# AdaLN block on one core: the probability floor added once per batch as a bias, query and key rows regrouped straight from SBUF, gates in two steps

## The chip, the cores and the metric

The kernel runs on one core of a Trainium2 chip. A core has TensorE (PE, matrix products; PEld is its weight load), VectorE (DVE), ScalarE (ACT), GpSimd (POOL) and SyncE (SP), which issues DMAs. Each engine runs its own instructions in the order in which they were written and waits on semaphores for the others. The metric is the device time of one execution in microseconds (us), lower is better.

## The reference

It is a transformer block with adaptive layer norm, on x of 4 batches, 512 positions and 256 features: attention with 16 heads of 16, ALiBi bias and causal mask, then a mixture of 8 LoRA experts, of which each position takes two.

```python
h = _layernorm(x, axis=-1) * (1 + ca) + sa
...
scores = jnp.einsum('bhqd,bhkd->bhqk', q, k) * SCALE
scores = scores + rel[None, None] * alibi_slopes[None, :, None, None]
causal_mask = pos[None, :] > pos[:, None]
scores = jnp.where(causal_mask[None, None], -jnp.inf, scores)
attn = jnp.maximum(jax.nn.softmax(scores, axis=-1), 1e-10)
attended = jnp.einsum('bhqk,bhkd->bhqd', attn, v)
...
h1 = base1 + xf @ A1.T @ B1.T * LORA_SCALE
h3 = base3 + xf @ A3.T @ B3.T * LORA_SCALE
act = jax.nn.silu(h1) * h3
out = act @ w2.T + act @ A2.T @ B2.T * LORA_SCALE
```

What matters here: after the softmax every probability is lifted to at least 1e-10, the masked ones (future keys) too, so each query also takes 1e-10 times the sum of the values of all keys it may not see.

## The kernel before

The work is cut into 8 half batches, s = 0 to 7, of 256 queries; s = 2b is the first half of batch b and sees 256 keys, s = 2b + 1 sees 512. A half batch passes through: layer norm (`xhat1`) and transpose (`h1T`), projections (`qk`, `v`), two passes over the scores, the product with the values (`pv`), the output projection (`y`), the residual (`x1`), a second norm (`ln2`, `xhat2`), and six tiles of the experts' hidden layer (`base`, `lora0`, `lora1`, `down_t`, `down_o`).

The first pass (`p1` on PE, `max` on DVE, `exp1` on ACT) finds each row's maximum and sum, from which POOL makes the logarithm (`log`, `lse`); SP brings it as rows into the tile QA. The second pass (`p2`, lines 1067 to 1072) gives normalised probabilities with keys on partitions, `exp2` on ACT writes them to `prob`, POOL zeroes the future ones (`mask`, line 610), DVE lifts all to 1e-10 (`floor`, line 880: one TENSOR_SCALAR over 1536 columns, and for odd s another over 2048).

`pv` (lines 1073 to 1098) takes four heads g at a time, each in 32 of the 128 columns of PE. Key blocks that the queries may not see at all have no probabilities in `prob`. Their share, 1e-10 times the sum of the values, comes from line 1097: a constant tile `floor_c` of 128 columns is multiplied with `Vsuf`, sums of value blocks that POOL makes (lines 566 and 567). For even s these are 8 products a `pv`, for odd s 4. Each fp32 product is two instructions of PE in the trace. `att` (line 716) then copies the sum from PSUM to SBUF on ACT.

The scores' products are in bf16, in three parts whose sum is the fp32 value: `hi` on ACT writes the first (line 678), `split` on DVE the other two (lines 841 to 847), all into `qk_p`. Head dimensions must then stand on the partitions: SP writes `qk_p` to a buffer in DRAM (`write`, line 498) and, when that has landed, reads it back as rows of QA and KA (`regroup`, lines 507 and 452; for s = 0 ACT issues the keys' rows). `hi` of s may run when the write of s - 1 has landed.

In the experts, `t0` and `t1` on ACT give a tanh, `g0` and `g1` on DVE two instructions each (lines 945 and 949): the first makes the gate in `sil`, the second multiplies by the other branch and gives `act1` or `act2`, which PE's `lora1`, `down_t` and POOL's `gw0`, `gw1` wait for.

The order on each engine is no loop order. `timetable()` lists each step with its engine, a cost, an aim (a due time) and what it follows; `plan()` simulates the engines with these costs and always takes, of the steps that could start first, the one with the smallest aim. The table SHIFT moves the aims by kind of step, FIRST, PACE_A and the like by stage. The result is a fixed order per engine and a PSUM bank for each step; the chip then keeps this order whatever the costs really are.

## Time and profile before

| | |
|---|---|
| median of 3 runs | 560.41 us (560.16 to 561.02) |
| the profiled execution | 560.54 us |
| its span, first to last instruction | 558.7 us |
| PE busy | 508.8 us, 91% of the span |
| DVE busy | 420.7 us, 75% |
| ACT busy | 308.5 us, 55% |
| POOL busy | 284.7 us, 51% |

The median tells what the kernel takes, the profiled execution where. The span leaves out about 1.8 us around the first and last instruction. An engine's busy time counts overlapping instructions once. Attention and experts of different half batches lie side by side from about 100 to 450 us; ahead of that is a ramp with attention alone, behind it only experts.

### The profile page before, as it was taken

How to read it: one execution, taken by the hardware profiler on the slowest of the kernel's cores; microseconds unless marked ns; L12 is line 12 of the kernel's file. 1: busy time of each engine (PE TensorE's matmuls, PEld its weight loads, DVE VectorE, ACT ScalarE, POOL GpSimd, SP SyncE). 2: the span in 40 equal slices, each digit the busy share in tenths (PEclk: the TensorE clock that was granted, in tenths of full speed). 3: DMA queues.
4: the chain of work that ended last, by engine and by line, in shares of the span. 5: the costliest groups of instructions: out<-in, count | busy, mean ns of one | idle time of the engine just before them, and what ended most of it. 6: DMA issues, size and time to landing. Idle time of an engine off the chain costs nothing.

```text
span 558.7 us, 10970 instructions
## 1 busy us (share of the span) xinstructions
PE 508.8 (91%) x3632; PEld 387.9 (69%) x3632; DVE 420.7 (75%) x1317; ACT 308.5 (55%) x932; POOL 284.7 (51%) x544
## 2 busy tenths in 40 slices
PE   3975986979999999999998899999999999999996
PEld 2742454867777776777776677766777788788883
DVE  6599688977899699799879995888874763834633
ACT  2259885239378487766885578476583521212210
POOL 8545535344466365664665347374535434434543
PEclk9975587999999999999999899999999999999999
DMA  8675900420230015024000231400000000000000
GB/s 243 170 189 105 291 18 0 117 57 1 83 90 21 2 31 142 1 63 129 3 1 3 88 103 35 139 2 2 21 3 3 1 19 1 1 20 0 8 13 20
DMA packets 29626, 31.24 MB, mean 56 GB/s; under 512 B 6017, under 2 KB 25217, under 8 KB 29569
## 3 DMA queue, kind: packets, MB, share of 16 engines
q1 hardware_dynamic: 27840, 27.59, 17.5%
q0 software_dynamic: 1440, 2.16, 1.4%
q10 hardware_dynamic: 288, 0.79, 0.6%
q8 instruction: 29, 0.48, 0.4%
q14 instruction: 29, 0.23, 0.1%
HBM read 21.81 MB, written 8.39 MB: 54 GB/s over the span
## 4 chain that ended last, share of the span: by engine, by line
PE 49%; DVE 31%; ACT 12%; issue 4%; DMA 1%; POOL 1%; SPq 1%; POOLq 0%; DVEq 0%; ACTq 0%
PE ps L1175 9%; PE ps L1162 8%; ACT ps L689 6%; PE ps L1091 5%; DVE ps L870 5%; PE ps L1195 4%; ACT prob L711 4%; PE ps L1025 4%; DVE prob L880 3%; PE ps L1187 2%; PE ps L1188 2%; PE ps L1107 2%; PE ps L1070 2%; DVE act L949 2%; DVE sil L945 2%
## 5 line engine op out<-in xcount | busy, mean ns | idle before, releaser
L689 ACT ACTIVATE ps<-ps,shift 128x256 f32<-128x256 f32 (+3 forms) x256 | 129.4, 523 | 42.8 <-DVE shift L870 42.6
L870 DVE CUSTOM_DVE_ANT_0 ps<-ps,masks 128x256 f32<-128x256 f32 (+3 forms) x256 | 118.8, 517 | 21.5 <-PE ps L1054 16.8
L711 ACT ACTIVATE prob<-ps 128x512 f32<-128x512 f32 x160 | 83.6, 626 | 11.2 <-PE ps L1070 11.1
L1175 PE MATMUL ps<-um,b 128*128 128x256 f32 x320 | 83.9, 386 | 4.0 <-DVE act L949 3.7
L1162 PE MATMUL ps<-h2T,w 128*128 128x256 f32 x352 | 84.6, 381 | 0.2
L945 DVE SCALAR_TENSOR_TENSOR sil<-sil,ps 128x256 f32<-128x256 f32 (+1 forms) x96 | 40.1, 418 | 59.4 <-ACT sil L760 34.5
L1162 PEld LDWEIGHTS ps<-h2T,w 128*128 128x128 f32 x352 | 64.9, 190 | 9.3 <-issue 0.4
L636 POOL TENSOR_TENSOR gsum<-act,pickWT 128x256 f32<-128x256 f32 (+1 forms) x48 | 38.7, 807 | 63.1 <-DVE act L949 63.1
L1175 PEld LDWEIGHTS ps<-um,b 128*128 128x128 f32 x320 | 57.5, 190 | 15.8 <-DVE act L949 4.7
L610 POOL TENSOR_SCALAR_AFFINE_SELECT prob<-prob 128x512 f32<-128x512 f32 x64 | 47.8, 767 | 39.9 <-ACT prob L711 39.9
L629 POOL TENSOR_TENSOR gw<-act,pickWT 128x256 f32<-128x256 f32 (+1 forms) x48 | 36.2, 754 | 53.8 <-DVE act L949 50.6
L1052 PE MATMUL ps<-KA,QA 102*128 102x256 bf16 (+1 forms) x256 | 51.2, 281 | 11.2 <-ACT ps L689 6.7
L880 DVE TENSOR_SCALAR prob<-prob 128x1536 f32<-128x1536 f32 (+1 forms) x48 | 54.4, 1149 | 5.5 <-POOL prob L610 5.3
L689 ACT ACTIVATION_READ_ACCUMULATOR ps<-ps,shift 128x1 f32 x256 | 57.9, 227 | 0.0
L1070 PE MATMUL ps<-QA,KA 105*128 105x256 bf16 (+1 forms) x384 | 50.7, 265 | 2.9 <-DVE act L949 1.0
L1195 PE MATMUL ps<-w,gsum 128*128 128x256 f32 x192 | 50.4, 385 | 0.5 <-POOL gsum L639 0.5
L760 ACT ACTIVATE sil<-ps 128x256 f32<-128x256 f32 (+1 forms) x48 | 18.4, 384 | 51.2 <-PE ps L1175 45.6
L1091 PE MATMUL ps<-prob,V 128*32 128x256 f32 (+1 forms) x768 | 43.2, 359 | 2.6 <-DVE prob L880 1.4
L1070 PEld LDWEIGHTS ps<-QA,KA 105*128 105x128 bf16 x384 | 32.1, 101 | 18.5 <-ACT prob L711 4.7
L754 ACT ACTIVATE sil<-ps 128x256 f32<-128x256 f32 (+1 forms) x48 | 18.9, 393 | 46.1 <-PE ps L1175 35.7
L1052 PEld LDWEIGHTS ps<-KA,QA 102*128 102x128 bf16 x256 | 23.2, 101 | 28.9 <-ACT ps L689 14.7
L949 DVE TENSOR_TENSOR act<-ps,sil 128x256 f32<-128x256 f32 (+1 forms) x96 | 40.8, 425 | 3.3
(150 smaller groups left out, 914.0 us busy)
## 6 DMA issues: line engine op xcount, KB each, us to landing
qk_scratch<-qk_p SPq DMA_DIRECT2D x32, 192.0 KB, 2.3
QA<-qk_scratch SPq DMA_DIRECT2D x96, 64.0 KB, 2.3
KA<-qk_scratch SPq DMA_DIRECT2D x14, 192.0 KB, 2.9
result<-xs SPq DMA_DIRECT2D x8, 256.0 KB, 2.2
KA<-qk_scratch SPq DMA_DIRECT2D x14, 128.0 KB, 3.0
xs<-in_x SPq DMA_DIRECT2D x1, 1536.0 KB, 8.2
w<-in_w13T SPq DMA_DIRECT2D x1, 1408.0 KB, 6.3
prob<-in_wmod POOLq DMA_DIRECT2D x1, 1024.0 KB, 10.9
```

Source lines behind the costliest of these rows:

```text
L689: last = activation(scores, scores, ACT.Exp, scale=-1.0, bias=shift[:, s % 2, h, blk % 2:blk % 2 + 1], accum_out=zsum[:, s % 2, h, blk % 2 ...
L711: activation(prob_of(s, g)[:, at * 512:(at + 1) * 512], bank_of("p2", s, i), ACT.Exp).then_inc(sem["p2_exp"], 1)
L870: last = nc.vector.tensor_tensor_reduce(out=scores, in0=scores, in1=qmask[:, S - wide:S], scale=-1.0, scalar=3.3e38, op0=ALU.add, op1=ALU. ...
L880: ts(some, some, PROB_FLOOR, None, ALU.max).then_inc(sem["floored"], 1)
L945: linked(stt(out=sil[m0:m0 + m, slot, :], in0=sil[0:m, slot, :], scalar=1.0, in1=hidden[0:m, 0:HS], op0=ALU.add, op1=ALU.mult))
L949: tt(dst[0:m, turn, :], h3, sil[m0:m0 + m, slot, :], ALU.mult).then_inc(sem[f"act{slot + 1}_ready"], 1)
L1052: last = mm(dst[:, c:c + min(seen, HS)], q, KA[0:R_NORM, keys_of(b, 0), h, 0:min(seen, HS)], start=True, stop=True)
L1070: last = mm(dst[:, c:c + wide], KA[0:R_ALL, keys_of(b, blk // 2), h, blk % 2 * P:(blk % 2 + 1) * P], QA[0:R_ALL, u, h, first % 2 * P:first ...
L1091: mm(dst[32 * c:32 * c + 32, first:HS], V[:, j, h, :], prob_of(s, g)[:, c0:c0 + HS - first], start=fresh and j == 0, stop=True, skip_group ...
L1162: mm(dst[:, j * HS:(j + 1) * HS], w13[:, k, c0 + j * P:c0 + (j + 1) * P], h2T[:, s % 2, k, :], start=j == 0 and k == 0, stop=True, skip_gr ...
L1175: last = mm(dst[:, j * HS:(j + 1) * HS], b13[:, c0 + j * P:c0 + (j + 1) * P], um[:, s % 2, 2 * slot + j, :], start=False, stop=True, skip_ ...
L1195: last = mm(dst[:, i * D:(i + 1) * D], gsum[:, turn, i * P:(i + 1) * P], w2[:, f, :], start=f == 0 and i == 0, stop=True, skip_group_check ...
```

## The change

It does three things, and the timetable is laid out anew around them.

1. **The floor.** `floor` on DVE now takes the larger of the probability and 1e-10 and subtracts 1e-10 in the same instruction (line 885 after), so masked keys give zero. What is missing is then the same for every query of a batch: 1e-10 times the sum of all its values. POOL adds up the four value blocks (`vall`, three instructions instead of two), PE multiplies once per batch with a constant tile of 2 columns (`lift`, line 1113 after, 16 products), ACT copies that to `lifts`, and `att` adds it as the bias of an ACTIVATE with Identity instead of a COPY. The products with `floor_c` in `pv` go.
2. **The rows.** The buffer in DRAM and `write` go. `regroup` copies each part of `qk_p` from SBUF to QA and KA, 6 DMAs for the queries as before and 6 for the keys instead of 3. `qk_p` is now read until the rows have landed, so `hi` of s waits for the rows of s - 1.
3. **The gates.** `g0` and `g1` are cut into `s0`, `g0`, `s1`, `g1`, which the timetable can place apart. The instructions are the same.
4. **The timetable** has new costs for these steps and new numbers in SHIFT, FIRST and PACE_A.

```diff
-    Q_DMAS = sum(many for _, many, _ in Q_RUNS)
+    PARTS_Q = [part for _, many, part in Q_RUNS for _ in range(many)]
+    PARTS_K = [part for _, many in K_RUNS for part in range(many)]
...
-        FIRST, PACE_A, FIRST_F, PACE_F, AHEAD = 23.8, (14.0, 25.2), 76.0, 9.72, 23.6
-        SHIFT = dict(down_t=11, share=10, p2=-4, h1T=8, down_o=12, lse=2, hi=-4, xhat2=-1, max=-1, pickT=5, h2=1, lora0=1, u=4, lcopy=-4, log=2, v=4, v_sb=-4, x1=-1, pick=-1, gw1=2, split=16, um1=2, lora1=-4, qk=-2, exp2=-9, h2T=4, g1=-2, t1=-4, att=-4, t0=-4, weigh=8)
+        FIRST, PACE_A, FIRST_F, PACE_F, AHEAD = 24.3, (15.0, 25.2), 76.0, 9.72, 23.6
+        SHIFT = dict(down_t=19, share=10, p2=-4, h1T=7, down_o=14, lse=-6, hi=-4, xhat2=-1, max=-1, pickT=5, h2=1, lora0=1, u=12, lcopy=-2, log=19, v=4, v_sb=-4, x1=-1, pick=-1, gw1=2, split=16, um1=2, lora1=4, qk=-2, exp2=-9, g1=-2, t1=-4, att=-6, t0=-2, weigh=4, s1=-14, lrow=-16, mask=-4, floor=1, logit=-1, regroup=-2, write=8, gw0=4, top=3, exp1=1, xhat1=4)
...
-                step("act", "hi", s, n, cost=0.75, aim=ahead + n, after=[("qk", s, n), s and ("write", s - 1, n)])
+                step("act", "hi", s, n, cost=0.75, aim=ahead + n, after=[("qk", s, n), s and ("regroup", s - 1, n), s == 1 and ("regroup_k", n)])
                 step("dve", "split", s, n, cost=1.8, aim=ahead + n, after=[("hi", s, n)], gives=("qk", s, n))
-                step("sp", "write", s, n, cost=1.1, aim=ahead + n, after=[("split", s, n), s > 1 and ("regroup", s - 2, n)], lag=5.0)
                 if s == 0:
-                    step("act", "regroup_k", n, cost=1.5, aim=ahead + n, after=[("write", s, n)], lag=3.0)
-                step("sp", "regroup", s, n, cost=3.2 if s == 0 else 4.2, aim=ahead + n, after=[("write", s, n), s > 1 and ("p2", s - 2, N2[u] * (n + 1) // 2 - 1)], lag=4.0)
+                    step("act", "regroup_k", n, cost=3.0, aim=ahead + n, after=[("split", s, n)], lag=3.0)
+                step("sp", "regroup", s, n, cost=3.0 if s == 0 else 6.0, aim=ahead + n, after=[("split", s, n), s > 1 and ("p2", s - 2, N2[u] * (n + 1) // 2 - 1)], lag=3.0)
...
-            step("pool", "vsuf", b, cost=2.5, aim=aim, after=[("v_sb", b, 0), ("v_sb", b, 1), b and ("pv", 2 * b - 1, NG - 1)])
+            step("pool", "vall", b, cost=3.9, aim=aim, after=[("v_sb", b, 0), ("v_sb", b, 1), b and ("lift", b - 1)])
+            step("pe", "lift", b, cost=0.4, aim=aim + 4, after=[("vall", b)], take=True)
+            step("act", "lifted", b, cost=0.15, aim=aim + 4, after=[("lift", b), b and ("att", 2 * b - 1, NK - 1)], gives=("lift", b))
...
-                step("dve", "g0", n, cost=0.72, aim=aim, after=[("t0", n), n >= NTURN and ("down_t", n - NTURN), n >= NTURN and ("gw1", n - NTURN)])
+                step("dve", "s0", n, cost=0.37, aim=aim, after=[("t0", n)])
+                step("dve", "g0", n, cost=0.36, aim=aim, after=[("s0", n), n >= NTURN and ("down_t", n - NTURN), n >= NTURN and ("gw1", n - NTURN)])
...
-            for row, many in K_RUNS:
-                queue.dma_start(KA[row * DH:(row + many) * DH, keys_of(s // 2, s % 2), n * HK:(n + 1) * HK, :],
-                                scratch[KT + n, s % 2, 0:many].rearrange("c (d h) q -> (c d) h q", d=DH)).then_inc(sem[f"{landed}_{n}"], 16)
+            for row, part in enumerate(PARTS_K):
+                queue.dma_start(KA[row * DH:(row + 1) * DH, keys_of(s // 2, s % 2), n * HK:(n + 1) * HK, :],
+                                qk_p[:, KT + n, part, :]).then_inc(sem[f"{landed}_{n}"], 16)
...
-                elif kind == "write":
+                elif kind == "regroup":
                     s, n = key
                     need("qk_split", 2 * s + n + 1)
-                    need(f"rows_landed_{n}", rows_landed(s - 2))
-                    for t in PAIRS[n]:
-                        sp.dma_start(scratch[t, s % 2].rearrange("c p q -> p c q"), qk_p[:, t]).then_inc(sem[f"parts_out_{n}"], 16)
-                elif kind == "regroup":
-                    s, n = key
-                    heads = slice(n * HK, (n + 1) * HK)
-                    sp.wait_ge(sem[f"parts_out_{n}"], 32 * (s + 1))
                     if s > 1:
                         need("p2_ps", nth2(s - 2, N2[s % 2] * (n + 1) // 2 - 1))
-                    for row, many, part in Q_RUNS:
-                        for i in range(many):
-                            sp.dma_start(QA[(row + i) * DH:(row + i + 1) * DH, s % 2, heads, :],
-                                         scratch[n, s % 2, part].rearrange("(d h) q -> d h q", d=DH)).then_inc(sem[f"rows_landed_{n}"], 16)
+                    for row, part in enumerate(PARTS_Q):
+                        sp.dma_start(QA[row * DH:(row + 1) * DH, s % 2, n * HK:(n + 1) * HK, :],
+                                     qk_p[:, n, part, :]).then_inc(sem[f"rows_landed_{n}"], 16)
                     if s > 0:
                         rows_of_keys(sp, s, n, "rows_landed")
...
-                elif kind == "vsuf":
+                elif kind == "vall":
                     b, = key
                     need("v_ready", 2 * b + 2)
-                    need("pv_ps", nth_pv(2 * b - 1, NG - 1))
-                    linked(tt(Vsuf[:, 1], V[:, 2], V[:, 3], ALU.add))
-                    tt(Vsuf[:, 0], V[:, 1], Vsuf[:, 1], ALU.add).then_inc(sem["vsuf_ready"], 1)
+                    need("lift_ps", b)
+                    tt(Vall[:, 0], V[:, 0], V[:, 1], ALU.add)
+                    linked(tt(Vall[:, 1], V[:, 2], V[:, 3], ALU.add))
+                    tt(Vall[:, 0], Vall[:, 0], Vall[:, 1], ALU.add).then_inc(sem["vall_ready"], 1)
...
-                    need(f"parts_out_{n}", 32 * s)
+                    need(f"rows_landed_{n}", rows_landed(s - 1))
+                    if s == 1:
+                        need(f"first_keys_landed_{n}", 16 * len(PARTS_K))
...
-                    nc.scalar.copy(att[:, k, :], bank_of("pv", s, 2 * k)[:, 0:HS]).then_inc(sem["att_ready"], 1)
+                    need("lift_ready", s // 2 + 1)
+                    activation(att[:, k, :], bank_of("pv", s, 2 * k)[:, 0:HS], ACT.Identity, bias=lifts[:, k, 0:1]).then_inc(sem["att_ready"], 1)
+                elif kind == "lifted":
+                    b, = key
+                    need("lift_ps", b + 1)
+                    need("att_ready", octet(2 * b - 1, NK - 1))
+                    nc.scalar.copy(lifts[:].rearrange("p k n -> p (k n)"), bank_of("lift", b)[:, 0:2 * NK]).then_inc(sem["lift_ready"], 1)
...
-                    ts(some, some, PROB_FLOOR, None, ALU.max).then_inc(sem["floored"], 1)
+                    ts(some, some, PROB_FLOOR, PROB_FLOOR, ALU.max, ALU.subtract).then_inc(sem["floored"], 1)
...
+                elif kind in ("s0", "s1"):
+                    s, f, m, turn = of_step(*key)
+                    n, = key
+                    slot, m0 = int(kind == "s1"), 0 if f < NF else FT
+                    need(f"tanh{slot}", n + 1)
+                    stt(out=sil[m0:m0 + m, slot, :], in0=sil[0:m, slot, :], scalar=1.0, in1=bank_of("base", n)[0:m, 0:HS], op0=ALU.add,
+                        op1=ALU.mult).then_inc(sem[f"sig{slot}"], 1)
                 elif kind in ("g0", "g1"):
                     s, f, m, turn = of_step(*key)
                     n, = key
                     slot, dst = (0, act1) if kind == "g0" else (1, act2)
                     m0 = 0 if f < NF else FT
-                    need(f"tanh{slot}", n + 1)
-                    hidden = bank_of("base", n)
-                    linked(stt(out=sil[m0:m0 + m, slot, :], in0=sil[0:m, slot, :], scalar=1.0, in1=hidden[0:m, 0:HS], op0=ALU.add, op1=ALU.mult))
+                    need(f"sig{slot}", n + 1)
...
-                    need("vsuf_ready", b + 1)
+                    need("v_ready", 2 * b + 2)
...
-                    for i in range(2 if u == 0 else 1):
-                        for c, h in heads:
-                            v = V[:, 3, h, :] if u else Vsuf[:, i, h, :]
-                            last = mm(dst[32 * c:32 * c + 32, i * P:(i + 1) * P], v, floor_c[:], start=False, stop=True, skip_group_check=True)
                     last.then_inc(sem["pv_ps"], 1)
+                elif kind == "lift":
+
+                    b, = key
+                    need("vall_ready", b + 1)
+                    dst = take("lift", b)
+                    for k in range(NK):
+                        for odd in range(2):
+                            for c in range(G):
+                                last = mm(dst[32 * c:32 * c + 32, 2 * k:2 * k + 2], Vall[:, 0, G * (2 * k + odd) + c, :], floor_c[:],
+                                          start=k == 0 and odd == 0, stop=True, skip_group_check=True)
+                    last.then_inc(sem["lift_ps"], 1)
```

Three places where the order moves. First ACT at the start of the program: `hT` is the transposed input of a half batch, `KA<-` the keys' rows of s = 0, `zsum<-ps` the first `exp1`. Before:

```order
L668 ACTIVATE hT<-ps,mod_t 128x256 x4
L678 ACTIVATE qk_p<-ps,b_qk 128x256 x4
L452 DMA KA<-qk_scratch 48x2048
L452 DMA KA<-qk_scratch 32x2048
L452 DMA KA<-qk_scratch 16x2048
L678 ACTIVATE qk_p<-ps,b_qk 128x256 x2
L452 DMA KA<-qk_scratch 48x2048
L452 DMA KA<-qk_scratch 32x2048
L452 DMA KA<-qk_scratch 16x2048
L678 ACTIVATE qk_p<-ps,b_qk 128x256 x2
L658 COPY gates<-ps 128x512 x4
L689 ACTIVATE ps,zsum<-ps,shift 128x256 x4
```

And now:

```order
L665 ACTIVATE hT<-ps,mod_t 128x256 x2
L677 ACTIVATE qk_p<-ps,b_qk 128x256 x4
L456 DMA KA<-qk_p 16x8x256 x12
L665 ACTIVATE hT<-ps,mod_t 128x256 x2
L655 COPY gates<-ps 128x512
L677 ACTIVATE qk_p<-ps,b_qk 128x256 x4
L655 COPY gates<-ps 128x512 x3
L688 ACTIVATE ps,zsum<-ps,shift 128x256 x4
```

The second half batch's `hT` stood with the first's and now stands behind twelve DMA issues; before, six issues stood behind both.

Then PE around `y` of the first half batch (`ps<-wo,att`); `ps<-prob,V` is `pv`, `ps<-QA,KA` is `p2`. Before:

```order
L1070 MATMUL ps<-QA,KA 128x256 x4
L1070 MATMUL ps<-QA,KA 128x128 x4
L1070 MATMUL ps<-QA,KA 128x256 x2
L1091 MATMUL ps<-prob,V 32x256 x4
L1091 MATMUL ps<-prob,V 32x128 x4
L1097 MATMUL ps<-floor_c,Vsuf 32x128 x8
L1070 MATMUL ps<-QA,KA 128x256 x8
L1107 MATMUL ps<-wo,att 128x256 x4
L1070 MATMUL ps<-QA,KA 128x256 x2
```

And now:

```order
L1102 MATMUL ps<-prob,V 32x256 x4
L1102 MATMUL ps<-prob,V 32x128 x4
L1124 MATMUL ps<-wo,att 128x256 x4
L1081 MATMUL ps<-QA,KA 128x256 x4
L1081 MATMUL ps<-QA,KA 128x128 x4
L1081 MATMUL ps<-QA,KA 128x256 x8
L1026 MATMUL ps<-ident,xhat1 128x128 x4
L1081 MATMUL ps<-QA,KA 128x256 x4
```

The products with `floor_c` are gone, `y` directly follows the `pv` where eight products of `p2` stood between, and the transpose `h1T` of the third half batch (`xhat1`) comes 16 products behind `y`.

Last DVE around `x1` of the first half batch (`ps<-ps,gates` and `xs<-xs,ps`); BN_STATS over four blocks is the first norm's statistics for a whole later batch, `ISA ps,shift` a `max`. Before:

```order
L776 TENSOR_SCALAR logv1<-vbits1 128x4
L769 BN_STATS stats<-xs 128x6 x4
L772 BN_AGGR mv1<-stats 128x2 x4
L774 TENSOR_SCALAR veps1<-mv1 128x4
L775 CAST vbits1<-veps1 128x4
L776 TENSOR_SCALAR logv1<-vbits1 128x4
L886 TENSOR_TENSOR ps<-ps,gates 128x512
L887 TENSOR_TENSOR xs<-xs,ps 128x512
L779 TENSOR_TENSOR ra<-seed1 128x4
```

And now:

```order
L875 ISA ps,shift<-ps,masks 128x512
L875 ISA shift 128x1
L811 TENSOR_SCALAR xhat1<-xs,mv1,rstd1 128x256 x2
L875 ISA ps,shift<-ps,masks 128x384
L875 ISA shift 128x1
L875 ISA ps,shift<-ps,masks 128x512
L875 ISA shift 128x1
L891 TENSOR_TENSOR ps<-ps,gates 128x512
L892 TENSOR_TENSOR xs<-xs,ps 128x512
L875 ISA ps,shift<-ps,masks 128x384
L875 ISA shift 128x1
```

Two statistics passes stood directly ahead of `x1`; now there is one, further ahead, with its `xhat1` already done, and the other pass comes after `ln2`.

## Rows read from the trace of the kernel before

**Rows 1.** Stretches: length, busy time of each engine, instructions, granted clock.

```profile
60.00:80.00 20.00, 17.35 (x157) 9.22 (x157) 13.59 (x38) 17.09 (x51) 8.72 (x24) 0.67 0.54 169
80.00:100.00 20.00, 14.48 (x103) 11.45 (x101) 17.16 (x58) 13.12 (x33) 9.00 (x20) 0.81 0.00 0
100.00:450.00 350.00, 334.84 (x2713) 257.47 (x2713) 289.62 (x900) 227.21 (x688) 186.10 (x360) 1.00 0.16 45
450.00:545.00 95.00, 93.99 (x452) 78.93 (x451) 49.38 (x136) 18.21 (x47) 40.65 (x55) 1.00 0.03 9
```

**Rows 2.** Chain that ended last, pieces in order: start, length, what.

```profile
38.87 9.78 ACT ps L689 x48
...
66.48 0.85 PE ps L1097 x16
...
70.17 0.66 PE ps L1097 x16
...
82.69 1.32 DVE stats L769 x4
```

**Rows 3.** Stretches, of line 1097 alone.

```profile
60.00:100.00 40.00, 3.70 (x64) 2.94 (x64) 0.74 0.27 85
100.00:450.00 350.00, 13.95 (x320) 9.39 (x320) 1.00 0.16 45
```

**Rows 4.** Groups by shape: busy, mean ns; idle before, releaser.

```profile
L880 DVE TENSOR_SCALAR prob<-prob 128x1536 f32<-128x1536 f32 x32 | 33.0, 1033 | 5.4 <-POOL prob L610 5.3
...
L880 DVE TENSOR_SCALAR prob<-prob 128x2048 f32<-128x2048 f32 x16 | 22.1, 1383 | 0.1
...
L1125 PE MATMUL ps<-gate_w,h2T 128*128 128x8 f32 x64 | 7.9, 251 | 1.1 <-ACT h2T L729 1.1
...
L716 ACT COPY att<-ps 128x256 f32<-128x256 f32 x16 | 6.0, 374 | 7.2 <-PE ps L1097 6.8
...
L566 POOL TENSOR_TENSOR Vsuf<-V 128x512 f32<-128x512 f32 x4 | 5.1, 1268 | 23.9 <-DVE V L860 23.9
...
L748 ACT ACTIVATE pickWT<-ps,half_c 128x256 f32<-128x256 f32 x8 | 3.9, 483 | 0.0
```

**Rows 5.** Timeline of PE: start, length, what, idle before.

```profile
90.70 1.02 PE L1015 MATMUL ps<-ident,xhat 128*128 128x128 f32 x4 [4.41 <-DVE xhat L806]
...
214.98 0.40 PE L1097 MATMUL ps<-floor_c,V 128*32 128x128 f32 x8
215.31 0.92 PE L1175 MATMUL ps<-um,b 128*128 128x256 f32 x3
```

**Rows 6.** Groups by shape from 80 to 110 us, DVE.

```profile
L880 DVE TENSOR_SCALAR prob<-prob 128x2048 f32<-128x2048 f32 x2 | 2.4, 1220 | 0.0
...
L880 DVE TENSOR_SCALAR prob<-prob 128x1536 f32<-128x1536 f32 x2 | 1.9, 954 | 0.0
...
L806 DVE TENSOR_SCALAR xhat<-xs,mv,rstd 128x256 f32<-128x256 f32 x4 | 1.4, 403 | 0.0
```

**Rows 7.** Timeline of DVE near the first x1.

```profile
85.08 0.70 DVE L886 TENSOR_TENSOR ps<-ps,gates 128x512 f32<-128x512 f32 x1
```

**Rows 8.** Timeline of the start, all engines.

```profile
26.09 2.17 ACTq L452 DMA_DIRECT2D KA<-qk_scratch  x3
...
28.77 0.92 ACTq L452 DMA_DIRECT2D KA<-qk_scratch  x2
...
37.98 0.42 DVE L870 CUSTOM_DVE_ANT_0 ps<-ps,masks 128x256 f32<-128x256 f32 x1
```

**Rows 9.** Waits between 38 and 60 us: total, times, longest.

```profile
PE ps L1052 <- DMA KA<-qk_scratch: 3.6, 1, 3.6
```

**Rows 10.** Timeline of SP, the closest two writes of projections.

```profile
320.21 1.27 SPq L498 DMA_DIRECT2D qk_scratch<-qk_p  x2
...
342.00 6.90 SPq L498 DMA_DIRECT2D qk_scratch<-qk_p  x4
```

**Rows 11.** DMA issues on the page: KB each, us to landing.

```profile
KA<-qk_scratch SPq DMA_DIRECT2D x14, 192.0 KB, 2.9
```

32 lines of the change are left out of this document (17 added, 15 removed).

## The prediction

> **What bounds the kernel now.** I read the stretches first [rows 1]. From 100 to 450 us, where attention and experts lie side by side, PE is busy 334.8 of 350 us (95.7%) at full granted clock, DVE 289.6 (83%), ACT 227.2 (65%), POOL 186.1. From 450 to 545 PE is busy 94.0 of 95. So for four fifths of the span an instruction taken from PE shortens the kernel almost by its own length, and DVE is the engine that comes next. The ramp is different: from 60 to 100 PE is busy 31.8 of 40 us at a granted clock of 0.67 and 0.81, and the chain that ended last [rows 2] runs through ACT's `exp1` (9.8 us in one piece from 38.87), then mostly DVE (second statistics pass at 82.69); PE's line 1097 stands in it with only 0.85 and 0.66 us. The longest pause of PE there is 4.41 us, ended by DVE's `xhat1` at 90.70 [rows 5].
>
> **The change part by part.** The sum is made against the profiled execution, 560.54 us, which is 0.13 above the median of the runs.
>
> *The products with the constant.* Line 1097 is 384 instructions and 17.65 us of PE busy: 3.70 in 60 to 100 and 13.95 in 100 to 450 [rows 3]. The timeline agrees: a `pv` of an odd half batch has 8 of them and the next product starts 0.33 us after the first [rows 5], so 16 such `pv` make 5.3 and the 16 even ones, with twice as many, 10.6, 15.9 together at full clock. All go. In the full stretch I count all: -13.95. In the ramp I count only what stands in the chain, -1.5 (ends: 0 and -3.7).
>
> *The lift.* Four times 16 products of 2 columns, 32 instructions each. No row shows a product of 2 columns against 32 columns of weights. From below: the weight loads of line 1097, which have the same weights, take 9.39 us for 320, 29 ns each, so 0.94 us a lift. From above: line 1125, 8 columns but 128 columns of weights, has 7.9 us for 64, 123 ns each [rows 4], 3.95 us a lift. Nearest is line 1097 itself, 13.95 for 320, 44 ns, since its products are short and its weights are the same: 1.40 us a lift. The first lift falls into the ramp, where PE waits for ACT anyway; three fall into the full stretch: +4.2 (ends +2.8 and +11.8). The lift also brings a wait: it stands on PE behind `v` of its batch and, for later batches, a few rows ahead of the first `pv`, and everything on PE is queued behind it while POOL makes the sum, now three additions of 1.27 us [rows 4] instead of two. Before, the first `pv` waited for two such. Between `v` and the lift PE has scores, a tile of experts and a norm's transpose in its order, about as long; I take 0 and keep +1.5 a batch as the end. POOL itself is busy 53% of the stretch.
>
> *The floor on DVE.* The same 48 instructions with a second operation. From 1536 to 2048 columns the time rises from 954 to 1220 ns [rows 6], 0.52 ns a column. If the second operation leaves that alone the price is 0. That is not certain: the only wide TENSOR_SCALAR from SBUF to SBUF with two operations in this stretch is `xhat1`, and its 256 columns take 403 ns [rows 6]. With the 154 ns that the floors have beside their columns (954 - 1536 x 0.52), the floors' pace would make it 288 ns; 403 means 0.97 ns a column, half that pace. It differs from the floors in a second thing: its two scalars are read per partition, while the floor's are constants, before and after. I take 0, and keep the other end as a rival: 32 x 1536 + 16 x 2048 = 81,920 columns, 0.52 ns more each, +42.6 us of DVE.
> The Trainium skill (VectorE: DVE Perf Modes, "What auto-detection actually checks") says the engine doubles its rate for a single source when source and destination lie in SBUF, and names no condition on a second operation; by this rule alone the floors keep their speed and the sum stands. The trace does not support the rule as it is put, since `xhat1` meets it and runs at half the pace; so I do not give the slow floor a chance near zero.
>
> *`att` on ACT.* From a COPY of 374 ns to an ACTIVATE with Identity; the same shape with Identity elsewhere takes 483 [rows 4]. 16 x 0.11 = 1.7 us. ACT has a third of the stretch free and `y` has other products ahead of it on PE: 0 (ends 0 and +1.7).
>
> *The rows.* 32 writes to DRAM and their landing go. Their latency was waited for once after the start, 3.6 us of PE before the first product of s = 1 [rows 9], and there the chain runs through ACT's unbroken `exp1` [rows 2]: nothing gained. The price could be the new wait: `hi` of s on ACT, with all of ACT's exponentials queued behind it, waits for the rows of s - 1. The two closest half batches are written at 320.21 and 342.00 [rows 10], 21.8 us apart; twelve issues at 0.60 us, the ACT queue's price below, and a landing of 2.9 us [rows 11] are 10.1 us. Cover of 11 us: price 0. If it failed, ACT would stand for the difference, and the products waiting for ACT's exponentials with it.
>
> *The start.* Before, ACT issues the first three of six DMAs for the keys at 26.09, the last two from 28.77 to 29.69 [rows 8], 3.6 us for six, 0.60 each; the twelve now take 7.2 us and stand ahead of `hT` of the second half batch, so its projections on PE come later than they could. Against this the issues need not wait for the write (they can start right behind `split`), and half of the first batch's V moves behind the first eight `max`. DVE's first `max` is at 37.98 [rows 8]; I expect it between 36 and 40. Taken: 0 (ends -2 and +2).
>
> *The order in the ramp.* Before, the second statistics pass occupies DVE from 82.69 [rows 2] to the start of `x1` at 85.08 [rows 7], and PE then pauses 4.41 us. Now that pass comes after `x1` and `ln2`, and `h1T` of the next batch has its `xhat1` before `x1`. I count the pass: -2.4 (ends 0 and -4.4, the whole pause).
>
> *The gates in two steps.* The same instructions; DVE may place others between. Neither gains nor costs by itself; ends -1 and +1.
>
> *Closer quarters.* With PE's share gone, DVE's 289.6 us must fit into some 341 instead of 350 us. PE's 15.2 us of pauses in the stretch are waits for chains over DVE and ACT that do not get shorter: +1.0 (ends 0 and +5).
>
> Sum: 560.54 - 13.95 + 4.2 + 1.0 - 1.5 - 2.4 = 547.9; on the scale of the median 547.8 us.
>
> **The rivals.**
> *A, slow floors (the other side).* The subtraction costs DVE its double rate in all 48 floors. By the split of line 1097's instructions five sixths, 35.5 us, fall into the full stretch: DVE would need 325.1 there, PE 334.8 - 13.95 + 4.2 = 325.1 too. Two engines that wait for each other would not both be at 95.7%; at 90% the stretch takes 361.2, +11.2; the other 7.1 us lie in the ramp on DVE, which the chain runs through. 560.5 + 11.2 + 7.1 - 1.5 - 2.4 = 575 us. It is slower than before from the point where that share drops under 93.7%. For it: `xhat1`. Against it: `xhat1`'s scalars are of another kind. Chance 0.07.
> *B, the saving is eaten.* PE is relieved but DVE and ACT, in their new order, release its products later, so that the pauses grow by 6 us instead of 1 and the ramp gives nothing for the order: 547.9 + 5 + 2.4 = 555 us (552 to 559). For it: DVE is at 83% already, and PE's new wait for POOL's sums; against it: the 95.7% of PE were reached with the same DVE load. Chance 0.14.
> *C, the order gives more.* The whole pause of 4.41 goes and a third of the 15.2 us of pauses in the full stretch: 547.9 - 2 - 5 = 541 us (538 to 543). For it: PE is idle 8.2 us in 60 to 100; against it: no row says which pause the order would close. Chance 0.16.
> *D, no change*: the products with the constant were hidden beside other products of PE (they run in 32 columns). Against it: in rows 5 the next product starts only behind them. Within 0.2%, chance 0.03.
>
> **How the numbers follow.** Forecast 547.8, its own range 543 to 552, chance 0.60; A 0.07, B 0.14, C 0.16, D 0.03. The range that should hold the time 8 times in 10 reaches into B and C: 541 to 556. It leaves out A, D, the top of B and the bottom of C. About 0.2%, 1.1 us, is what a measurement of this kernel can tell from no change. Faster by more: 0.60 + 0.16 + 0.13 of B = 0.89; within: 0.03; slower: A and a hundredth of others, 0.08.
>
> **What the profile after would show.** Right: line 1097 has no successor in `pv`; PE's busy time falls by 11 to 14 us; lifts near 1.4 us each; floors at about 954 and 1220 ns where POOL does not disturb them; the stretch in which PE is over 95% busy keeps that share; `x1` of the first half batch at 83 or earlier and a pause of PE behind it of under 2.5 us. Wrong: floors of 1750 ns or more (A); PE's share in the full stretch under 94% with DVE's `max`, floors or `act` as releasers (B); `hi` on ACT waiting for DMAs to KA or QA, or a first `max` after 40 us.

## The result and the profile after

| | before | after |
|---|---|---|
| median of 20 runs | 560.35 us (559.76 to 561.10) | 556.16 us (553.76 to 560.94) |
| the profiled execution | 560.54 us | 558.21 us |
| its span | 558.7 us | 556.4 us |
| PE busy | 508.8 us | 505.6 us |
| DVE busy | 420.7 us | 409.6 us |

The changed kernel is faster: ratio 0.9932, 95% interval 0.9914 to 0.9949, 4.2 us. The forecast was 547.8, a gain of 12.6; two thirds of it are not there. The time lies above the forecast's own range (543 to 552) and just above the wide one (541 to 556). The runs of the changed kernel also differ among themselves by 7 us, those of before by 1.3. The three slowest had a mean granted clock of 0.942 to 0.945, the three fastest 0.957 to 0.960, so part of that spread goes with the clock. It does not explain the missing gain: over all its runs the changed kernel has a mean clock of 0.953, the kernel before 0.955, and a straight line through the 20 runs gives 556.1 us at 0.955.

Stretches of the profiled execution after, columns as in [rows 1]:

```profile
0.00:60.00 60.00, 39.92 (x201) 25.96 (x201) 42.83 (x173) 29.25 (x106) 37.00 (x82) 0.87 0.78 167
60.00:100.00 40.00, 30.62 (x210) 18.01 (x212) 27.17 (x84) 30.45 (x84) 12.35 (x29) 0.68 0.22 65
...
100.00:450.00 350.00, 333.91 (x2491) 252.92 (x2480) 285.71 (x913) 231.43 (x700) 191.14 (x380) 0.98 0.12 32
```

In the full stretch PE is as busy as in [rows 1] (334.8), although 320 products with the constant are gone from it (here and below a product is counted as in [rows 3], as one instruction of the trace), and the clock is 0.98 instead of full: 13.7 us of the stretch were granted 1.2 GHz, 3.4 before. So either other work moved in, or the same work took longer, or the products had been worth less than counted. The groups of the page show that the parts that had been doubtful on DVE and ACT went well (groups by shape, busy and mean ns, idle before):

```profile
L885 DVE TENSOR_SCALAR prob<-prob 128x1536 f32<-128x1536 f32 x32 | 33.4, 1042 | 24.8 <-POOL prob L607 16.8 <-ACT prob L710 8.0
L885 DVE TENSOR_SCALAR prob<-prob 128x2048 f32<-128x2048 f32 x16 | 19.8, 1236 | 0.1
...
L716 ACT ACTIVATE att<-ps,lifts 128x256 f32<-128x256 f32 x16 | 7.7, 478 | 12.1 <-PE ps L1102 12.1
```

The two-operation floors take 1042 and 1236 ns against 1033 and 1383 in [rows 4]: the subtraction is free. What is new is the idle time ahead of them, 24.8 us, most of it for POOL's masks. The first lift, from PE's timeline:

```profile
49.06 0.61 PE L1113 MATMUL ps<-floor_c,Vall 128*32 128x2 f32 x32
```

32 products take 0.61 us at the low clock, where 1.40 at full clock had been taken. The start, from the timeline of ACT (ACTq is its DMA queue) and of DVE:

```profile
21.96 0.66 ACTq L456 DMA_DIRECT2D KA<-qk_p  x1
22.25 0.47 ACT L677 ACTIVATE qk_p<-ps,b_qk 128x256 bf16<-128x256 f32 x1
22.65 7.44 ACTq L456 DMA_DIRECT2D KA<-qk_p  x11
30.14 1.02 ACT L665 ACTIVATE hT<-ps,mod_t 128x256 f32<-128x256 f32 x2 [7.43 <-issue]
...
37.60 0.84 ACT L677 ACTIVATE qk_p<-ps,b_qk 128x256 bf16<-128x256 f32 x2 [1.83 <-DMA QA<-qk_p]
...
40.45 0.43 DVE L875 CUSTOM_DVE_ANT_0 ps<-ps,masks 128x256 f32<-128x256 f32 x1
```

The first `max` comes at 40.45, against 37.98 in [rows 8]: `hT` of the second half batch stands behind 7.4 us of key DMAs, and `hi` then waits 1.83 us for rows of the first. SP is late too (its queue; the first line is from before, the others from after):

```profile
53.94 1.88 SPq L515 DMA_DIRECT2D QA<-lse_t  x3
...
21.95 19.70 SPq L503 DMA_DIRECT2D QA<-qk_p  x18
41.69 4.03 SPq L456 DMA_DIRECT2D KA<-qk_p  x6
...
59.23 7.95 SPq L511 DMA_DIRECT2D QA<-lse_t  x6
```

The rows of the first logarithms (`lse_t`) are issued at 59.23 instead of 53.94. Row DMAs of about 0.63 us each stand ahead of them, and now the loads of the experts' weights too, from 53.48 to 59.2; before, the first of these rows went ahead of the loads. PE and DVE at the first `x1`:

```profile
84.45 1.51 PE L1102 MATMUL ps<-prob,V 128*32 128x256 f32 x16 [2.02 <-DVE prob L885]
86.60 3.75 PE L1124 MATMUL ps<-wo,att 128*128 128x256 f32 x8 [0.64 <-issue]
...
92.96 0.60 PE L1026 MATMUL ps<-ident,xhat 128*128 128x128 f32 x4
...
90.45 0.70 DVE L891 TENSOR_TENSOR ps<-ps,gates 128x512 f32<-128x512 f32 x1 [2.04 <-PE ps L1124]
```

The pause of 4.41 us ahead of the transpose [rows 5] is gone, but the transpose itself is at 92.96 instead of 90.70: everything ahead of it had become later. Part of that is the clock: `y`, the 8 products at 86.60, takes 3.75 us at 1.2 GHz, where it took 1.89 at 83.08 before.

### The profile page after: what moved, and what is told of

Its sections match the earlier page's. It is cut to its first block, busy times and chain, and to the rows that moved or that the text cites. A ratio compares the mean times of both kernels' runs of the same rounds, so it can differ in the third digit from the quotient of the medians.

```text
span 556.4 us, 10465 instructions
## 1 busy us (share of the span) xinstructions
PE 505.6 (91%) x3376; PEld 381.1 (68%) x3376; DVE 409.6 (74%) x1317; ACT 309.7 (56%) x936; POOL 283.5 (51%) x548
## 4 chain that ended last, share of the span: by engine, by line
PE 51%; DVE 23%; ACT 7%; SPq 6%; issue 5%; POOL 3%; DMA 3%; ACTq 1%; POOLq 0%; DVEq 0%
PE ps L1179 9%; PE ps L1192 9%; PE ps L1102 6%; PE ps L1212 5%; DVE ps L875 5%; PE ps L1081 4%; PE ps L1204 3%; PE ps L1036 3%; PE ps L1205 3%; ACT prob L710 3%; ACT ps L688 2%; SPq L456 2%; PE ps L1124 2%; SPq L503 2%; PE ps L1063 2%
## 5 line engine op out<-in xcount | busy, mean ns | idle before, releaser
L1192 PE MATMUL ps<-um,b 128*128 128x256 f32 x320 | 85.2, 390 | 3.3 <-DVE act L960 3.1
L1179 PEld LDWEIGHTS ps<-h2T,w 128*128 128x128 f32 x352 | 64.4, 190 | 10.8 <-issue 1.4
L885 DVE TENSOR_SCALAR prob<-prob 128x1536 f32<-128x1536 f32 (+1 forms) x48 | 52.6, 1107 | 24.9 <-POOL prob L607 16.8
L607 POOL TENSOR_SCALAR_AFFINE_SELECT prob<-prob 128x512 f32<-128x512 f32 x64 | 45.5, 729 | 49.6 <-ACT prob L710 49.5
L1081 PE MATMUL ps<-QA,KA 105*128 105x256 bf16 (+1 forms) x384 | 52.7, 275 | 11.2 <-DMA QA<-lse_t 6.1
L688 ACT ACTIVATION_READ_ACCUMULATOR ps<-ps,shift 128x1 f32 x256 | 55.4, 216 | 0.0
L1081 PEld LDWEIGHTS ps<-QA,KA 105*128 105x128 bf16 x384 | 33.8, 105 | 28.5 <-DMA QA<-lse_t 7.9
L765 ACT ACTIVATE sil<-ps 128x256 f32<-128x256 f32 (+1 forms) x48 | 18.5, 386 | 52.2 <-PE ps L1192 49.4
L1102 PEld LDWEIGHTS ps<-prob,V 128*32 128x32 f32 x768 | 22.5, 112 | 25.4 <-DVE prob L885 8.7
```

Of the source, the lines that this page charges most:

```text
L607: nc.gpsimd.affine_select(out=some, in_=some, pattern=[[0, 4], [1, P]], compare_op=ALU.is_ge, fill=0.0, base=0, channel_multiplier=-1).the ...
L688: last = activation(scores, scores, ACT.Exp, scale=-1.0, bias=shift[:, s % 2, h, blk % 2:blk % 2 + 1], accum_out=zsum[:, s % 2, h, blk % 2 ...
L885: ts(some, some, PROB_FLOOR, PROB_FLOOR, ALU.max, ALU.subtract).then_inc(sem["floored"], 1)
L1081: last = mm(dst[:, c:c + wide], KA[0:R_ALL, keys_of(b, blk // 2), h, blk % 2 * P:(blk % 2 + 1) * P], QA[0:R_ALL, u, h, first % 2 * P:first ...
L1102: last = mm(dst[32 * c:32 * c + 32, first:HS], V[:, j, h, :], prob_of(s, g)[:, c0:c0 + HS - first], start=fresh and j == 0, stop=True, ski ...
L1179: mm(dst[:, j * HS:(j + 1) * HS], w13[:, k, c0 + j * P:c0 + (j + 1) * P], h2T[:, s % 2, k, :], start=j == 0 and k == 0, stop=True, skip_gr ...
```

## The experiments

In all of them "order kept" means that each old instruction stands on its engine where it stood before. That matters, because the planner makes another order out of every changed cost or step. Each kernel ran in turn with the kernel before, whose median was 560.3 to 560.6 us each time. The theories and rivals are those of the expectations, which stand ahead of each group's results.

### Parts of the change, planned anew

```diff
 # e1: floors, lift and bias in att alone      numbers of the order as before
 # e2: straight rows alone                     numbers of the order as before
 # e3: the changed kernel, rows by DRAM        new numbers
 # e4: the changed kernel                      numbers of the order as before
```

> The kernel before with the floor part alone: products with floor_c gone, one lift per batch, the subtraction in DVE's floors, att with a bias; rows still by DRAM, gates in one step, numbers of the order as before. Theory 1 (the straight rows and the start that they delay took the gain): 560.4 - 13.95 + 3 x 0.6 = about 548 us, 546 to 551, PE busy down by 12 to 15 us, low clock for about as long as before (48 us in all). Theory 2 (the new order took it): the same, 546 to 551, if the order of before suits the shorter pv too. Theory 3 (relieved PE gets a lower granted clock, whatever relieves it): 554 to 558, with more than 50 us at the low clock and drops of the clock behind 100 us.

> The kernel before with the rows part alone: QA and KA filled straight from SBUF, six DMAs instead of three for each block of keys, no scratch, hi waits for the rows of the half batch ahead. Theory 1: +5 to +7 us, 565 to 568 us, first max at about 40.4 us, first lrow on SP behind the twelve key DMAs and the loads (later than 58 us; 53.94 before). Theory 2: no change, 559 to 562, the rows cost nothing by themselves. Theory 3: 559 to 563.

> The changed kernel with the rows by DRAM as before (writes, three DMAs for a block of keys), everything else and the new numbers of the order kept. Theory 1: 548 to 551 us, first max below 39 us, first p2 at about 58. Theory 2 (the new order costs): 554 to 557, no better than the changed kernel. Theory 3: 554 to 557 with a low clock for 50 us or more.

> The changed kernel with the numbers of the order of before (FIRST, PACE_A, SHIFT, the cost of a mask). Theory 1: 555 to 559 us, as the changed kernel, since the rows are still straight. Theory 2: 548 to 551 us. Theory 3: 554 to 558.

Measured: e1 572.0 us (ratio 1.0235, 1.0211 to 1.0258), e2 576.8 (1.0314, 1.0286 to 1.0342), e3 557.0 (0.9940, 0.9924 to 0.9957), e4 581.5 (1.0365, 1.0348 to 1.0381). No theory had e1 above before, e2 above 568 or e4 above 559; e3 alone is where theories 2 and 3 had put it. What follows: a part of the change (e1, e2) or the whole of it (e4) together with the old numbers is 12 to 21 us slower than before, more than any single cost in the prediction. The planner had made an order with other waits in it. From 100 to 450 us PE stands idle 30.5 us in e1, 24.8 in e2 and 31.8 in e4, against 15.2 before, 16.1 after and 17.0 in e3. In e1, the products with the values wait 7.9 us for floors, against 3.8 us of all waits at most in the kernels with the old order kept (e6):

```profile
L1101 PE MATMUL ps<-prob,V 128*32 128x256 f32 (+1 forms) x768 | 43.9, 364 | 8.3 <-DVE prob L890 7.9
```

A part can therefore only be priced with the order held still. That is what the next four do.

e3 says one thing more. In it the start is early again (first `max` at 37.69, first `y` at 80.11, 2.8 and 6.5 us ahead of after), but of this lead 1.6 us are left at the last `b2`, and by medians e3 is no faster than the changed kernel. So theory 1 is out for the changed kernel: in its order the straight rows cost nothing that these runs can tell.

### The products and the rows, order kept

```diff
 # e5: order kept, the 384 products left out
-                    for i in range(2 if u == 0 else 1):
-                        for c, h in heads:
-                            v = V[:, 3, h, :] if u else Vsuf[:, i, h, :]
-                            last = mm(..., v, floor_c[:], start=False, ...)
 # e6: order kept, whole floor part; lift and its copy put in by hand
+    for b in range(B):
+        order["pe"].insert(order["pe"].index(("pv", 2 * b, 1)) + 1, ("lift", b))
+        order["act"].insert(order["act"].index(("att", 2 * b, 0)), ("lifted", b))
 # e7: the changed kernel, products put back
+                    for i in range(2 if u == 0 else 1):
+                        for c, h in heads:
+                            last = mm(..., V[:, 3 - i, h, :], tail_c[:], start=False, ...)
 # e8: order kept, straight rows; the writes drop out
```

> The kernel before with every instruction in its old place and only the 384 products with floor_c left out (what they add to the output, 1e-10 times sums of V, is missing). Theory P (PE bounds the full stretch, so an instruction taken from it counts almost whole; what was lost in the change is lost by the order in which the rest stands): 560.4 - 14 = 546 us, 545 to 549. Theory Q (PE is not the bound that its 95.7% makes it; the chains over DVE, ACT and POOL keep their pace and PE's pauses grow): 555 to 558 us, the sum of PE's idle time before its groups up by 8 to 12 us.

> The kernel before with the whole floor part (two-operation floors, lift, bias in att) but every old instruction in its old place: the numbers of the order are applied to the old costs, the 32 products of a lift stand directly behind the second pv of their batch in the same bank, and lifted directly ahead of att. Theory P: 547 to 551 us, 1 to 2 above the run without products. Theory Q: 556 to 559 us.

> The changed kernel in its own order, with 384 products of 128x128 against 32 columns of V behind the pv again (they add a wrong sum of 1e-10 times V: they are there for their time). Theory P: 556.2 + 14 = 570 us, 567 to 572. Theory Q: 557 to 561 us, since what PE gains or loses is taken up by its pauses.

> The kernel before with the straight rows but every other instruction in its old place (the writes drop out, the DMAs of the rows take the places of the old ones). Theory P: the straight rows cost what the start costs, first max 2 to 3 us later, and SP's queue is 24 issues of 0.6 us long ahead of the first lrow: 562 to 567 us, far below the 576.8 of the rows in a new order. Theory Q: 574 to 578 us, the rows themselves cost what the rows alone cost.

Measured: e5 555.1 us (0.9915, 0.9902 to 0.9927), e6 558.3 (0.9965, 0.9952 to 0.9978), e7 564.1 (1.0067, 1.0048 to 1.0085), e8 564.5 (1.0066, 1.0053 to 1.0079). For the products theory Q has the times of e5 and e6, and neither has e7, which says 8.0 us (by medians; the two profiled executions are 4.7 us apart). But Q's sign did not come: it wanted 8 to 12 us more of idle PE, and over the whole span PE is idle 49.9 us before and 51.6 in e5. Q met the number and not the reason. For the rows theory P has its numbers.

Why the products are worth so little is in PE's timeline at the same place of both kernels, the `pv` of an odd half batch and what comes behind it. Before, where the 8 products of [rows 5] stand between these two rows:

```profile
213.44 1.72 PE L1091 MATMUL ps<-prob,V 128*32 128x256 f32 x32
```

and without them, in e5:

```profile
210.44 1.72 PE L1091 MATMUL ps<-prob,V 128*32 128x256 f32 x32
212.09 0.48 PE L1170 MATMUL ps<-um,b 128*128 128x256 f32 x1
```

Before, from the start of the `pv` at 213.44 to the next step at 215.31 [rows 5] it is 1.87 us; without the products 1.65. The 8 products cost 0.22 us, not the 0.33 from their first start to the next step. The single records of the trace say why: four products for the four column groups start 7 ns apart, the first of the next four starts 109 ns after the first of these, and from the last start of a `pv` to the next step it is 202 to 205 ns where PE does not wait for something else, whether products with the constant or with the values came last. That end stays. So 384 products are 96 sets of four at 109 ns, 10.5 us at full clock, where the prediction had 15.9.

Of these 10.5 us 5.4 arrived. The starts of `y` on PE, in us, show where (read from the four traces):

| y of s | 0 | 1 | 2 | 3 | 4 | 5 | 6 | 7 | last b2 |
|---|---|---|---|---|---|---|---|---|---|
| before | 83.08 | 144.86 | 187.71 | 251.15 | 290.98 | 357.90 | 400.17 | 448.48 | 554.18 |
| e5 | 81.53 | 143.53 | 184.72 | 247.66 | 286.38 | 353.39 | 395.05 | 442.57 | 548.26 |
| e6 | 82.44 | 144.88 | 187.30 | 250.24 | 290.15 | 356.81 | 398.64 | 446.16 | 551.85 |
| e8 | 86.15 | 148.56 | 191.41 | 254.78 | 294.60 | 362.06 | 404.31 | 452.60 | 558.29 |

In e5 the lead is 1.55 us at the first `y`, 1.33 at the second and 5.9 at the end. The 80 sets of the full stretch (320 of 384 products) are 8.7 us, and the lead grows by 4.4 from the first `y` to the end. Of the other 4.3, 1.8 were won and lost again between 113 and 119 us, where the clock fell (e13, below): by the starts of the same steps in both traces the lead goes from 2.65 to 0.88 there. The remaining 2.5 went into longer pauses: from 100 to 450 us PE is idle 17.9 us in e5 and 15.2 before. Wherever PE soon waits for DVE or ACT, the time won ahead of that wait is lost in it; only a look at each wait tells, not the busy share. In e8 the loss is there at the first `y`, 3.1 us, and stays between 3.6 and 4.2 to the end: in this order nothing in 500 us gives back what the start loses. That is no rule for other orders, as e3 shows.

By the same table e6 lies behind e5 by 0.9 us at the first `y`, of which 0.7 were there at the first `max` already (38.63 against 37.95). These 0.7 are not the floor part's: they come from the first projections on PE, which took 9.59 us in this execution and 8.79 in e5's before POOL had added anything, and 8.78 and 8.77 in e11 and e14, which have the floor part too. e6 lies behind by 1.35 at the second, 2.6 at the third and fourth, 3.8 at the fifth and 3.6 at the end: some 1.2 us each in batches 1 and 2, little in batch 3. The place in batch 1, from the timelines of PE and POOL in e6:

```profile
162.14 0.86 PE L1102 MATMUL ps<-prob,V 128*32 128x256 f32 x16 [1.41 <-DVE prob L891]
...
156.24 1.28 POOL L570 TENSOR_TENSOR Vall<-V 128x512 f32<-128x512 f32 x1 [0.38 <-DVE V L871]
157.47 1.28 POOL L571 TENSOR_TENSOR Vall<-V 128x512 f32<-128x512 f32 x1
158.83 1.27 POOL L572 TENSOR_TENSOR Vall<-Vall 128x512 f32<-128x512 f32 x1
160.05 2.52 POOL L615 TENSOR_SCALAR_AFFINE_SELECT prob<-prob 128x512 f32<-128x512 f32 x3
```

POOL adds three times ahead of the masks instead of twice, DVE's floor waits for the mask, and PE waits 1.41 us for the floor, where it waited 0.27 in e5, 1.1 us more. In batch 2 the place is 262 us, with 0.8.

POOL's additions have a second price, which stands in before as well. The last two DVE instructions ahead of the first `max`, in before and, behind the dots, in e14, where POOL adds nothing:

```profile
35.56 0.82 DVE L846 CAST qk_p<-qk_r 128x512 bf16<-128x512 f32 x1
36.42 1.64 DVE L847 TENSOR_TENSOR qk_p<-qk_r,qk_p 128x512 bf16<-128x512 f32 x1
...
35.40 0.43 DVE L858 CAST qk_p<-qk_r 128x512 bf16<-128x512 f32 x1
35.86 0.69 DVE L859 TENSOR_TENSOR qk_p<-qk_r,qk_p 128x512 bf16<-128x512 f32 x1
```

In before POOL's two additions run beside them, from 34.83 to 37.51, and the two DVE instructions take 1.3 us longer; for the pair ahead of these, at 32.80 and 33.26, with POOL still idle, it was 0.43 and 0.69 in before too. The first `max` is at 37.98 in before and at 36.47 in e14.

### The wait of hi, the place of the sums, the clock in the ramp

```diff
 # e9 (changed kernel) and e10 (e8, order kept): own place for the parts of s = 0
+        qk_0 = w13[...].bitcast(BF16)...        # w13 is loaded later
-                    need(f"rows_landed_{n}", rows_landed(s - 1))
-                    if s == 1:
-                        need(f"first_keys_landed_{n}", 16 * len(PARTS_K))
+                    if s > 1:
+                        need(f"rows_landed_{n}", rows_landed(s - 1))
 # e11 (e6): POOL's additions behind the masks of the batch's first group
+        order["pool"].remove(("vsuf", b))
+        order["pool"].insert(order["pool"].index(("mask", 2 * b, 0, 1)) + 1, ("vsuf", b))
 # e12 (changed kernel): first pass's products twice for s = 0 and 1
-                    for h, blk, c in P1[u][i]:
+                    for h, blk, c in P1[u][i] * (1 + (s < 2)):
```

> The changed kernel, order unchanged, with the parts of the first half batch in a place of their own (the room of w13, which is loaded later), so that hi of the second half batch need not wait until the rows and keys of the first have been read out of qk_p. Theory W (the rows cost through this wait): first max 1 to 2 us earlier than 40.45, 554 to 555.5 us. Rival I (the issues themselves cost: 12 of 0.6 us on ACT ahead of hT(1), 24 and more on SP): no change, 555.5 to 557.

> The kernel before with the straight rows and every other instruction in its old place (564.5 us), and the parts of the first half batch in a place of their own. In the run without that place hi of the second half batch waited 10.8 and 5.6 us for DMAs of rows and keys and the first max came late, by the 3.8 us that stayed to the end. Theory W: the 3.8 us go, 560 to 561.5 us. Rival I: 563.5 to 565.

> The kernel before with the floor part and every old instruction in its old place (558.3 us), except that POOL's three additions for Vall stand behind the two masks of the first group of a batch, where they stood ahead of one. In the run with them ahead PE waited 1.4 instead of 0.3 us for the first floors of a batch, and 0.8 to 1.1 us were lost at each of three batches. Theory M (the third addition delays masks, floors and pv): 555.5 to 557 us. Rival L (the lift and its copy cost this much): 558 to 559.

> The changed kernel with the first pass's score products of the first two half batches made twice (each product of p1 for s = 0 and 1 is issued a second time into the same columns; the result stays the same), 96 products more, in the stretch in which PE is busy 13 of 20 us and its clock low. Theory C (the granted clock follows PE's idleness in the ramp, and the ramp loses by it): low clock shorter by 10 us or more in 40 to 80, and no more time than 556.2, perhaps 2 us less. Rival N (the clock there costs nothing, ACT's exponentials and DVE set the ramp): 556 to 558 whatever the clock does. Rival P (PE sets the ramp): 96 x 0.22 at low clock = 20 us more work, +5 us or more.

Measured: e9 555.8 us (0.9919, 0.9906 to 0.9931), e10 560.5 (1.0003, 0.9990 to 1.0015), e11 561.4 (1.0021, 1.0009 to 1.0034), e12 558.4 (0.9966, 0.9945 to 0.9987).

e10 settles the rows: the 4.0 us are gone. ACT in e8 and, behind the dots, in e10:

```profile
32.45 0.47 ACT L672 ACTIVATE qk_p<-ps,b_qk 128x256 bf16<-128x256 f32 x1 [10.78 <-DMA QA<-qk_p]
...
38.86 0.84 ACT L672 ACTIVATE qk_p<-ps,b_qk 128x256 bf16<-128x256 f32 x2 [5.58 <-DMA KA<-qk_p]
```

```profile
26.07 0.47 ACT L678 ACTIVATE qk_p<-ps,b_qk 128x256 bf16<-128x256 f32 x1 [4.39 <-issue]
...
31.07 0.84 ACT L678 ACTIVATE qk_p<-ps,b_qk 128x256 bf16<-128x256 f32 x2 [4.16 <-issue]
```

With the writes to DRAM the parts had been free once written; straight from SBUF they are held until the last row DMA has read them, and `hi` of the second half batch waits for that. The number of issues is nearly free: e10 has as many. In the changed kernel the same cure gives 0.4 us, within what the runs differ (e9 555.8 in four runs, after 556.2), which is rival I's number and not theory W's; the first `max` comes 0.9 us earlier (39.58). So what the wait costs there is open, and it is little: its order had already moved `hi` behind the rows, and its wait was 1.83 us, not 10.8.

e11 is a miss for both theories: 3.1 us slower than e6. (Its expectation names three places of loss; the third, at 305 us, was a longer period of low clock in e6 and no batch.) By the starts of the same steps in both traces e11 gains 1.0 us on e6 in batch 1, as theory M had it, and loses 1.7 in batch 2 and 3.7 in batch 3. Later sums delay the masks of the next group instead, and behind the waiting floor DVE's queue holds up the gates:

```profile
364.00 2.02 PE L1194 MATMUL ps<-um,b 128*128 128x256 f32 x4 [2.46 <-DVE act L962]
```

e12 raises the clock as theory C had it, and wins no time. The same stretch as above, in e12:

```profile
60.00:100.00 40.00, 34.71 (x295) 23.13 (x293) 33.49 (x102) 35.06 (x99) 16.00 (x44) 0.91 0.23 66
```

The clock is 0.91 instead of 0.68, the time 2.2 us more than 556.2, a little above rival N's. The 96 products more and the clock that they bought cannot be told apart in this sum; it only says that such filling doesn't pay here.

### Products kept in the ramp, sums on PE, the numbers alone

```diff
 # e13 (e5): products kept for s = 0 and 1
+                    for i in range(0 if s > 1 else 2 if u == 0 else 1):
 # e14 (e6, order kept) and e16 (e9): POOL adds nothing, PE takes all four blocks
+        order["pool"].remove(...)
-                        for odd in range(2):
+                        for j, odd in [(j, odd) for j in range(NB) for odd in range(2)]:
-                                last = mm(..., Vall[:, 0, ...], floor_c[:], ...)
+                                last = mm(..., V[:, j, ...], floor_c[:], ...)
 # e15: the kernel before with the new FIRST, PACE_A, SHIFT and cost of a mask alone
```

> The kernel before, order kept, with the products with floor_c left out for the half batches from 2 on and kept for 0 and 1 (what the others add, 1e-10 times sums of V, is missing from the output). Against the kernel without any, 32 + 64 = 96 products more, 24 quads. Theory K (PE relieved in the ramp gets less clock behind it, and that took 2 to 4 us): mean clock 0.955 or more, no low clock at 114, 552 to 554 us in spite of the products kept. Rival N (the clock's drop there has nothing to do with it, and the ramp's products count in part): 556 to 557.5 us, clock 0.95.

> The kernel before with the floor part and every old instruction in its old place (558.3 us), but POOL adds no blocks of V: the lift is 128 products over the four blocks instead of 32 over their sum. Theory M (POOL's additions delay masks, floors and what stands behind them on DVE): the 1.1 + 0.8 + 0.8 us at three batches go and more, PE's 3 x 96 x 7 ns = 2.0 us come: 556 to 557.5 us. Rival L (the lift and its copy cost it): 560 to 561 us.

> The kernel before with nothing but the new numbers of the order (FIRST, PACE_A, SHIFT, the cost of a mask). Theory O (numbers fit one code only; any other pair of code and numbers loses 12 to 20 us): 568 to 580 us. Rival B (the new numbers are the better order by themselves, and give what the changed kernel gains over its parts): 554 to 559 us.

> The changed kernel in its own order, with the parts of the first half batch in a place of their own (555.8 us) and the blocks of V added by PE (128 products to a lift) instead of POOL. In this order PE waited for Vall 0.5 us once, POOL's masks kept DVE waiting 16.8 us in all. Theory M: 553.5 to 555.5 us. Rival L: 556.5 to 558 us.

Measured: e13 555.6 us (0.9930, 0.9912 to 0.9947), e14 560.4 (0.9995, 0.9982 to 1.0008), e15 564.1 (1.0046, 1.0023 to 1.0069), e16 560.9 (1.0013, 0.9996 to 1.0031). One of e15's ten executions took 2382 us; the other nine lie between 560.6 and 566.5, with a median of 564.0.

e13 against e5: 96 of the products, 2.6 us of PE, are back, and the time is the same. Each theory has half: the time lies between both, nearer N's; the low clock at 114 us is gone, as K says, but the mean clock stays under K's 0.955 in most runs (stretches of e5, then of e13):

```profile
60.00:100.00 40.00, 32.45 (x205) 19.81 (x204) 31.77 (x105) 30.40 (x85) 17.59 (x44) 0.70 0.29 90
100.00:150.00 50.00, 46.06 (x333) 35.32 (x333) 39.98 (x123) 24.16 (x78) 25.10 (x40) 0.97 0.21 60
```

```profile
60.00:100.00 40.00, 31.84 (x261) 21.06 (x261) 31.29 (x96) 30.00 (x83) 17.62 (x44) 0.75 0.26 83
100.00:150.00 50.00, 46.08 (x369) 35.87 (x368) 40.11 (x129) 23.49 (x75) 24.44 (x40) 1.00 0.24 64
```

Without the ramp's products PE fell to 1.2 GHz once more, from 114.7 to 118.1 us, and by the starts of PE's steps e5 lost 1.8 us of its lead there, e13 0.5. What the ramp's products cost and what they kept of the clock came out equal. It is one pair of profiles; the mean clocks of the runs (0.948 to 0.950 in e5, 0.951 to 0.957 in e13) agree with it. That the products left out are what brings this low stretch is not shown: e7 has them all, in the other order, and falls to 1.2 GHz from 115.0 to 118.4 too.

e14 and e16 are where rival L has them, or above. With POOL's additions away PE no longer waited at the first `pv` of batch 1 and won 1.4 us there, but the lift over four blocks lost 1.6 us right behind it:

```profile
167.72 0.86 PE L1103 MATMUL ps<-prob,V 128*32 128x256 f32 x16
168.40 1.28 PE L1114 MATMUL ps<-floor_c,V 128*32 128x2 f32 x128
169.61 1.13 PE L1180 MATMUL ps<-h2T,w 128*128 128x256 f32 x4
```

From its start to the next step it takes 1.21 us. Over the full stretch such gains and losses nearly balance; the 2 us that e14 is behind e6 come from the ramp, from the first lift on:

```profile
67.83 1.66 PE L1114 MATMUL ps<-floor_c,V 128*32 128x2 f32 x108
71.06 0.49 PE L1114 MATMUL ps<-floor_c,V 128*32 128x2 f32 x20 [1.57 <-issue]
71.47 1.89 PE L1082 MATMUL ps<-QA,KA 105*128 105x128 bf16 x12
```

It takes 3.64 us to the next step, at the low clock, and 1.57 of them PE stands still in its midst for nothing that the profile shows; the lift of e6 takes 0.39 there. PE also stays at 1.2 GHz until 83.8 us in e14, until 68.4 in e6. e16 loses 5.1 us to e9; its lifts take 5.8 us of PE from start to start, those of e9 1.8, which is 4 of them. So M's mechanism is there, and PE is no cheaper place for the sums.

e15: the new numbers by themselves are 3.5 us worse on the old work; neither O nor B. They fit the new work (e4 is 25 us above after), so the gain of 4.2 us is a joint one of work and order.

### New numbers of the order

```diff
 # e17, e18 (e9): two independent sets of FIRST, PACE, AHEAD and SHIFT, and
-  cost=3.0 (keys), 3.0 and 6.0 (rows), 4.0 (load 3), 0.62 (mask)
+  cost=3.9,        3.8 and 7.6,        5.0,          0.75
-  hi of s = 1 after ("regroup", 0, n) and ("regroup_k", n)
```

> The changed kernel with the first half batch's parts in a place of their own and new numbers of the order (first set), made for the costs that the traces show: row DMAs 0.62 us each, masks 0.75. Theory O (the order still holds some 5 us or more of pauses): 547 to 553 us. Rival W (the pauses belong to the work, and a new set is as likely worse): 556 to 566 us.

> The same with a second set of numbers, found independently. Theory O: 548 to 554 us, near the first set. Rival W: 556 to 566 us, and unlike the first set.

Measured: e17 561.6 us (0.9993, 0.9968 to 1.0018; 555.2 to 564.1), e18 551.5 us (0.9841, 0.9828 to 0.9854; 550.8 to 552.6). Half of each expectation holds: an order that gives 4.6 us more than after exists, and a second set found in the same way is 10 us worse. e18 beats both kernels, 9.1 us less than before. It is ahead from the start, from the timelines of ACT and DVE (the parts of the first half batch lie in the tile `w` there):

```profile
21.96 4.57 ACTq L460 DMA_DIRECT2D KA<-w  x6
26.58 0.56 ACT L672 ACTIVATE hT<-ps,mod_t 128x256 f32<-128x256 f32 x1 [4.95 <-issue]
...
33.53 0.43 DVE L881 CUSTOM_DVE_ANT_0 ps<-ps,masks 128x256 f32<-128x256 f32 x1
```

Only six key DMAs stand ahead of `hT` of the second half batch, and the first `max` is at 33.53 instead of 40.45. The first tile of experts starts on PE at 96.16 instead of 103.35, and the last `b2` at 544.91 instead of 551.90: 7.2 us there, 7.0 here, in the profiled executions. By medians it is 4.6, since the profiled execution of after was one of its slower ones. Its stretch from 100 to 450 has PE at 332.87 us, no more than the others. That it wins because of the early start is not shown: an early start alone does not do it, since e3 (first `max` at 37.69) lost its lead on the way and e17 (37.80) is slower than after.

## Why the prediction failed, point by point

*The whole.* Of the gain of 12.6 us 8.4 are missing. e7 puts the products at 8.0 us in the changed kernel, where 15.45 had been counted, so they alone make 7.4 of the 8.4. By the parts at kept order the floor part gives 2.2 us (e6) and the rows cost 4.0 (e8), which together would be 1.7 us slower than before; if parts add, the new order and the split gates gave some 5.9 us. That is a subtraction and no run: e3 shows that the rows have another price in the new order, so the parts do not simply add.

*The products with the constant: -13.95 counted, -5.4 measured at kept order* (8.0 when put back into the new order). This is the step that failed most. Its price per product was wrong: "the next product starts 0.33 us after the first" took the 0.2 us at the end of every `pv` for part of the products. By 109 ns for a set of four the full stretch holds 8.7, not 13.95. And "In the full stretch I count all" was wrong: 4.4 of 8.7 arrived, 1.8 went with a longer time at the low clock, and 2.5 into pauses. The 95.7% of PE made it look like a bound nearly without pauses, but busy time contains the ends that lie over the next step, and the 15 us of real pauses are spread so that a part of what is won ahead of each is lost in it.

*The lift: +4.2.* Much too dear as products: 0.4 us each at full clock, 2.05 for all four in the changed kernel. The whole floor part costs 3.2 us more than leaving the products out (e6 against e5), near the number by another way: POOL's third addition delays masks, floors and `pv`, 1.1 us in batch 1 and 0.8 in batch 2 (e14 wins both back there, e11 the first), and 0.7 us of the profiled difference were there at the first `max` and are not the floor part's. How the rest divides is open, since both cures brought new costs. The wait of PE for Vall was 0.5 us in the changed kernel; taken 0.

*The floor on DVE: 0.* Right, 1042 and 1236 ns. Rival A is dead. The Trainium skill (VectorE: DVE Perf Modes, "What auto-detection actually checks") names no condition on a second operation, and the trace agrees for constants, with these two durations. That `xhat1` is slow may come from its per-partition scalars, which no run here tried apart.

*att: 0.* Its duration 478 ns as expected; nothing waits for it that showed.

*The rows: 0.* "Cover of 11 us: price 0" looked at the wrong pair, and [rows 10] are not the closest two writes either. Those are the first two, from SP's timeline before:

```profile
22.44 3.06 SPq L498 DMA_DIRECT2D qk_scratch<-qk_p  x4
...
33.98 4.99 SPq L498 DMA_DIRECT2D qk_scratch<-qk_p  x4
```

They are 11.5 us apart, and the `hi` of the two half batches follow within 9 us (19.41 and 28.35); there the new wait cost 4.0 us at kept order, and e10 shows that it is this wait and nothing else of the rows. In the changed order e3 and e9 find no such price.

*The start: 0, first `max` between 36 and 40.* It was 40.45. This is the sign that the prediction had named under Wrong, together with `hi` waiting for DMAs, and both came. The ends of 2 us were too narrow, since 7.4 us of issues ahead of `hT` can't be hidden at a place where nothing else is there to do; e18 shows that an order can have the first `max` 6.9 us earlier.

*The order in the ramp: -2.4, and -1.5 for the ramp's products.* Not there. The pause behind `x1` went as predicted, but one statistics pass still stands ahead of the floor that PE waits for, `x1` came at 90.45 (expected by 83), and the first tile of experts 1.5 us later than before. The ramp's products are worth nothing net (e13).

*Closer quarters: +1.0.* Too small, though within its ends: with the products gone and the order kept PE's pauses in the full stretch grew by 2.7 us (e5), with the whole floor part by 3.5 (e6).

*The gates: 0.* Not tried apart.

*The rivals.* B has the size (552 to 559 us) and in part the reason: savings lost in pauses. But in e5 the pauses take 2.5 us, and the larger part is the price of the products, which B left as it was. So B's number is in good part luck. Its sign, PE's share under 94%, did not come either; the share stayed at 95.4% and told nothing. D is refuted by the result and by e5, A by the floors, C by the ramp, though e18 shows that an order can give 4.6 us more than this one.

*The signs.* PE's busy time fell by 3.2 us, not 11 to 14: 17.65 minus 2.1 for the lifts were taken out, but busy time of overlapping products is no sum of what each adds. e5 shows it with nothing put in: busy falls from 508.8 to 501.1, 7.7 us. That should have been a warning: the union of line 1097's own records was counted as if nothing else lay under them.

## What to carry to other kernels

Price an instruction by the distance from the start of the step ahead of it to the start of the step behind it, with and without it, not by its busy time or by the distance from its own first start: the end of a group stays when the last of the group goes. When a copy falls away and a DMA reads the source directly, look who writes that source next, and look first at the start of the kernel, where nothing covers the wait. With a planned order, price a part only with the order held still: here order alone moved the same work by 12 to 25 us (e1 against e6, e2 against e8, e4 against after), more than the change itself. And a price found in one order need not hold in another: the rows cost 4.0 us in the old one and nothing that could be told in the new one.

## What the runs showed of the hardware

Products of 128x2 with 32 columns of weights start 7 ns apart within a set of four column groups, and 32 of them take 0.61 us at 1.2 GHz (after, at 49.06); a set of four products of 128 columns takes 109 ns at 2.4 GHz, and from the last of them to the first full-width step 202 to 205 ns pass. A DMA from SBUF to SBUF that fills 16 partitions of QA or KA takes 0.63 to 0.69 us of its issuing queue, on SP as on ACT; `hT` on ACT stood behind twelve of them for 7.4 us. Beside POOL's fp32 additions of 128x512 a DVE cast of 128x512 to bf16 took 0.82 us instead of 0.43, and a DVE TENSOR_TENSOR of that size with bf16 output 1.64 instead of 0.69 (before against e14). In the thin stretch from 60 to 100 us the mean clock was 0.68 in after, and 0.91 in e12, where PE had more to do; e12 was not faster.
